# Table ids held twice, as they are and less one, broadcast from a scratch in DRAM, with one comparison for two chunks of a one-hot

**Profile.** How to read it: one execution, slowest core, us unless ns; L and a number is a source line. 1 busy time by engine, 2 the same in 40 slices (tenths; PEclk the granted TensorE clock), 3 DMA queues, 4 the chain that set the end, 5 groups by cost and what they waited for, 6 DMA issues and landing times.

```text
span 114.6 us, 3552 instructions
## 1 busy us (share of the span) xinstructions
PE 102.1 (89%) x1508; PEld 82.0 (72%) x1508; DVE 63.3 (55%) x152; ACT 59.4 (52%) x89; POOL 64.8 (57%) x68
## 2 busy tenths in 40 slices
PE   4999799999999999899899776989869989996990
PEld 4986587876887665585678655988767879785960
DVE  3099999999999979999940080162000820009101
ACT  4049899999999997699930223022102243200310
POOL 3778778677777777787877767767740000000000
PEclk9999999999999999999999999999999999999999
DMA  1899998598799999731112212211220000000000
GB/s 57 226 345 389 388 387 281 164 350 243 174 357 335 262 277 294 258 97 52 46 46 73 53 46 56 69 47 46 63 57 6 6 3 0 6 6 0 6 0 1
DMA packets 7278, 15.95 MB, mean 139 GB/s; under 512 B 1726, under 2 KB 2494, under 8 KB 7262
## 3 DMA queue, kind: packets, MB, share of 16 engines
q1 hardware_dynamic: 5342, 11.79, 31.6%
q0 software_dynamic: 1920, 3.94, 12.6%
HBM read 15.72 MB, written 0.00 MB: 137 GB/s over the span
## 4 chain that ended last, share of the span: by engine, by line
PE 73%; DVE 6%; DMA 6%; ACT 5%; issue 5%; SPq 2%; DVEq 0%; ACTq 0%
PE GP L509 13%; PE GP L513 11%; PE GP L574 10%; PE L L603 8%; PE L L652 7%; PE TP L561 6%; DMA idp<-in_ids_picked 6%; PE L L509 4%; PE L L513 4%; DVE hot L468 3%; PE L L598 3%; PE GP L633 2%; PE L L539 2%; DVE lo L452 2%; ACT dist L353 1%
## 5 line engine op out<-in xcount | busy, mean ns | idle before, releaser
L265 POOL DMA_INDIRECT rows<-in_tbl,idx x60 | 64.0, 1066 | 19.1 <-issue 18.0
L468 DVE TENSOR_SCALAR hot<-idp,key 128x512 fp32r<-128x512 int32 x76 | 36.6, 498 | 7.1 <-DMA idp<-in_ids_picked 4.3
L509 PE MATMUL GP<-hot,hi 128*128 128x512 f32 x70 | 28.2, 419 | 1.5 <-ACT hot L358 0.6
L513 PE MATMUL GP<-hot,lo 128*128 128x512 f32 x70 | 26.4, 393 | 0.0
L408 DVE STREAM_TRANSPOSE G<-GP 128x672 f32<-128x672 f32 (+3 forms) x16 | 7.1, 484 | 32.6 <-PE GP L574 32.6
L509 PEld LDWEIGHTS GP<-hot,hi 128*128 128x128 f32 x70 | 13.0, 187 | 9.5 <-DVE hot L468 2.5
L452 DVE TENSOR_TENSOR lo<-raw,hi 128x384 fp32r<-128x384 f32 (+2 forms) x33 | 17.5, 538 | 0.0
L273 ACT ACTIVATE hi<-raw 128x1024 fp32r<-128x1024 f32 (+2 forms) x12 | 12.8, 1064 | 7.0 <-DMA raw<-in_tbl 7.0
L574 PE MATMUL GP<-ET 128*27 128x27 f32 x1024 | 12.8, 192 | 2.8 <-issue 2.8
L574 PEld LDWEIGHTS GP<-ET 128*27 128x27 f32 x1024 | 10.6, 104 | 5.8 <-issue 4.2
L353 ACT ACTIVATE dist<-idp,key 128x512 f32<-128x512 int32 x20 | 14.5, 724 | 0.5
(11 more groups left out here) (52 smaller groups left out, 84.6 us busy)
## 6 DMA issues: line engine op xcount, KB each, us to landing
raw<-in_tbl SPq DMA_DIRECT2D x6, 512.0 KB, 6.7
idp<-in_ids_picked SPq DMA_DIRECT2D x11, 256.0 KB, 7.9
raw<-in_tbl SPq DMA_DIRECT2D x4, 640.0 KB, 7.0
rows<-in_tbl,idx POOLq DMA_INDIRECT x60, 5.2
wp<-in_w_pairs SPq DMA_DIRECT2D x1, 702.0 KB
raw<-in_tbl SPq DMA_DIRECT2D x2, 256.0 KB, 5.0
wd<-in_w_dense SPq DMA_DIRECT2D x1, 512.0 KB, 8.3
w2s<-in_W_top SPq DMA_DIRECT2D x1, 512.0 KB, 13.8
```

Of the source, the lines that this page charges most:

```text
L265: pool.indirect_dma_start(out=rows[:, t % ROW_TILES, k, :], out_offset=None, in_=tables[f], in_offset=bass.IndirectOffsetOnAxis(ap=idx[:, ...
L468: nc.vector.tensor_scalar(hot[:, q % RING, :], row, key[:, kind(j), c:c + 1], None, ALU.is_equal).then_inc(s_hot[1], 1)
L509: nc.tensor.matmul(bank_of(j)[:, 0:n], hi[:, b, c, :], hot[:, (used(j) + c) % RING, 0:n], start=c == 0, stop=False)
L513: nc.tensor.matmul(bank_of(j)[:, 0:n], lo[:, b, c, :], hot[:, (used(j) + c) % RING, 0:n], start=False, stop=c == CH[j] - 1).then_inc(s_use ...
```

**Timings so far.**

- time, median of 3 runs: 116.73 us (115.69 to 119.47)
- the profiled execution, its own time: 116.47 us
- its span in the profile: 114.6 us
- PE busy: 102.1 us (89%), 1508 matmuls
- DVE busy: 63.3 us (55%)
- ACT busy: 59.4 us (52%)
- POOL busy: 64.8 us (57%)
- ScalarE for one one-hot of 512 columns: Abs 724 ns, Relu 634 ns
- ScalarE, a copy of 1024 columns: 1060 ns
- SyncE's queue: 11.79 MB, 31.6% of the 16 DMA engines' span
- a broadcast of ids, 256 KB: 7.9 us from issue to landing (median of 11)
- DMA moved: 15.95 MB in 7278 packets, 139 GB/s over the span

**Computes.**

```python
e = jnp.stack([tbl_f[ids[:, f]] for f in range(26)], axis=1)   # 26 embedding rows of 128 per sample
sd = jnp.einsum('bfd,bd->bf', e, dense)                        # dense: 512 x 128
ss = jnp.einsum('bfd,bgd->bfg', e, e)
pairs = ss[:, iu, ju]                                          # upper triangle
h = jnp.concatenate([dense, sd, pairs, dense], axis=1)
h = jnp.maximum(h @ W_top1 + b_top1, 0.0)                      # 607 x 512
h = jnp.maximum(h @ W_top2 + b_top2, 0.0)                      # 512 x 256
y = h @ W_top3                                                 # 256 x 1
```

**Patch.** The ids of the eleven tables are also loaded once into 11 partitions; VectorE makes a copy less one; both copies are stored to a scratch `ids2` in DRAM. From there each table's ids are broadcast as 2 x 512 on every partition (tables 1 to 10; table 0 keeps its 512 from the input). The key of chunk c+1 is the key of chunk c plus one, so comparing the ids with key c gives chunk c, and comparing the ids less one with key c gives chunk c+1: one operation of 1024 columns makes two neighbouring one-hots, on VectorE and (Abs, Relu) on ScalarE. ScalarE has the last two chunks of every table from 1 on. The ids have three buffers instead of four, and the dense weights are loaded into `h1T` instead of a tile of their own.

```diff
-ACT_CHUNKS = ((), (0, 1), (6, 7), (3, 7), (6, 7), (3, 7), (6, 7), (4, 9), (4, 9), (4, 9), (4, 9))
-SPACED = (0, 3, 4)
+ACT_CHUNKS = tuple(() if j == 0 else (ch - 2, ch - 1) for j, ch in enumerate(CH))
+IDS = 3
-        idp = sb("idp", [P, BUF, T, P], i32)
+        idp = sb("idp", [P, IDS, 2, T, P], i32)
-        dist = sb("dist", [P, NT])
+        dist = sb("dist", [P, 2, NT])
-        wd = sb("wd", [P, 2, H1])
+        ids2 = nc.dram_tensor("ids2", [NP, 2, NT], i32, kind="Internal").ap()
...
         def load_ids(queue, j):
+            if j == 0:
+                queue.dma_start(idp[:, 0, 0, :, :]..., ids_picked[0:1, :, :]....to_broadcast([P, NT])
+                                ).then_inc(s_idp[0], 16)
+                return
+            queue.dma_start(idp[:, j % IDS, :, :, :].rearrange("k s t p -> k (s t p)"),
+                            ids2[j:j + 1, :, :].rearrange("a s n -> a (s n)").to_broadcast([P, 2 * NT])
+                            ).then_inc(s_idp[j % IDS], 16)
...
             sp.dma_start(idx[:, :, :], ids.rearrange("(p t) f -> p t f", t=T)).then_inc(s_ids, 16)
+            sp.dma_start(idp[0:NP, IDS - 1, 0, :, :], ids_picked).then_inc(s_some, 16)
...
             def next_ids(j):
                 for e in range(2):
-                    sp.wait_ge(s_hot[e], built(e, j - BUF, CH[j - BUF] - 1))
+                    if built(e, j - IDS, CH[j - IDS] - 1):
+                        sp.wait_ge(s_hot[e], built(e, j - IDS, CH[j - IDS] - 1))
                 load_ids(sp, j)
...
-            for j in range(1, BUF):
-                load_table(sp, j)
-                load_ids(sp, j)
+            load_table(sp, 1)
+            sp.wait_ge(s_less, 1)
+            sp.dma_start(ids2, idp[0:NP, IDS - 1, :, :, :]...).then_inc(s_ids2, 16)
+            load_table(sp, 2)
+            sp.wait_ge(s_ids2, 16)
+            load_ids(sp, 1)
+            load_table(sp, 3)
+            load_ids(sp, 2)
             sp.dma_start(xr[:, :, :], x.rearrange("(p t) d -> p t d", t=T)).then_inc(s_xr, 16)
-            next_ids(BUF)
-            next_table(BUF)
-            next_table(BUF + 1)
-            for j in range(BUF + 2, NP):
+            for j in range(BUF, NP):
                 next_table(j)
                 next_ids(j - 1)
...
# ScalarE, for c in range(0, CH[j], 2)
-                    nc.scalar.activation(dist[:, :], idp[:, j % BUF, :, :]..., ACT.Abs,
+                    nc.scalar.activation(dist[:, :, :]..., idp[:, j % IDS, :, :, :]..., ACT.Abs,
                                          bias=key[:, kind(j), c:c + 1], scale=-1.0).then_inc(s_dist, 1)
...
-                    nc.scalar.activation(hot[:, q % RING, :], dist[:, :], ACT.Relu,
+                    nc.scalar.activation(hot[:, q % RING:q % RING + 2, :]..., dist[:, :, :]..., ACT.Relu,
...
# VectorE, w = 1 for table 0 and 2 for the others, for c in range(0, CH[j], w)
-                    if j > 0 and made not in (0, *(m + 1 for m in SPACED)):
-                        dve.wait_ge(s_hot[1], built(1, j, c) - 1)
-                    nc.vector.tensor_scalar(hot[:, q % RING, :], row, key[:, kind(j), c:c + 1], None,
-                                            ALU.is_equal).then_inc(s_hot[1], 1)
-                    if made in SPACED and SPACED.index(made) < len(los):
-                        split_lo(*los[SPACED.index(made)])
+                    nc.vector.tensor_scalar(hot[:, q % RING:q % RING + w, :]..., idp[:, j % IDS, 0:w, :, :]...,
+                                            key[:, kind(j), c:c + 1], None, ALU.is_equal).then_inc(s_hot[1], 1)
+                    if los:
+                        split_lo(*los.pop(0))
...
+            dve.wait_ge(s_some, 16)
+            nc.vector.tensor_scalar(idp[0:NP, IDS - 1, 1, :, :], idp[0:NP, IDS - 1, 0, :, :], -1.0, None,
+                                    ALU.add).then_inc(s_less, 1)
```

More of the change, by code:

```diff
@@ L121, in dlrm_kernel @@
         s_key = sem("s_key")
-        s_raw = [[sem(f"s_raw{b}"), sem(f"s_idp{b}")] for b in range(BUF)]
+        s_raw = [sem(f"s_raw{b}") for b in range(BUF)]
+        s_idp = [sem(f"s_idp{b}") for b in range(IDS)]
+        s_some = sem("s_some")
+        s_less = sem("s_less")
+        s_ids2 = sem("s_ids2")
         s_half = sem("s_half")
@@ L184, in builder, with width @@
             return 0 if c in ACT_CHUNKS[j] else 1
+        def width(j):
+            return 1 if j == 0 else 2
         def built(e, j, c):
-            return sum(len([b for b in range(CH[i]) if builder(i, b) == e and (i < j or b <= c)]) for i in range(j + 1))
+            return sum(len([b for b in range(0, CH[i], width(i)) if builder(i, b) == e and (i < j or b <= c)])
+                       for i in range(j + 1))
         def kind(j):
@@ L198, in load_table @@
             queue.dma_start(raw[:, j % BUF, 0:CH[j], :],
-                            tables[PICKED[j]].rearrange("(p c) d -> p c d", p=P)).then_inc(s_raw[j % BUF][0], 16)
+                            tables[PICKED[j]].rearrange("(p c) d -> p c d", p=P)).then_inc(s_raw[j % BUF], 16)
         def load_ids(queue, j):
-            queue.dma_start(idp[:, j % BUF, :, :].rearrange("k t p -> k (t p)"),
-                            ids_picked[j:j + 1, :, :].rearrange("a t p -> a (t p)").to_broadcast([P, NT])
-                            ).then_inc(s_raw[j % BUF][1], 16)
+            if j == 0:
+                queue.dma_start(idp[:, 0, 0, :, :].rearrange("k t p -> k (t p)"),
+                                ids_picked[0:1, :, :].rearrange("a t p -> a (t p)").to_broadcast([P, NT])
+                                ).then_inc(s_idp[0], 16)
[3 more added lines that the diff above has]
+                            ).then_inc(s_idp[j % IDS], 16)
         @block.sync
@@ L224, in _ @@
             first = tables[PICKED[0]].rearrange("(p c) d -> p c d", p=P)
-            sp.dma_start(raw[:, 0, 0:half, :], first[:, 0:half, :]).then_inc(s_raw[0][0], 16)
+            sp.dma_start(raw[:, 0, 0:half, :], first[:, 0:half, :]).then_inc(s_raw[0], 16)
             sp.dma_start(raw[:, 0, half:CH[0], :], first[:, half:CH[0], :]).then_inc(s_half, 16)
-            for j in range(1, BUF):
-                load_table(sp, j)
-                load_ids(sp, j)
+            load_table(sp, 1)
+            sp.wait_ge(s_less, 1)
+            sp.dma_start(ids2, idp[0:NP, IDS - 1, :, :, :].rearrange("j s t p -> j s (t p)")).then_inc(s_ids2, 16)
+            load_table(sp, 2)
[3 more added lines that the diff above has]
+            load_ids(sp, 2)
             sp.dma_start(xr[:, :, :], x.rearrange("(p t) d -> p t d", t=T)).then_inc(s_xr, 16)
-            next_ids(BUF)
-            next_table(BUF)
-            next_table(BUF + 1)
-            for j in range(BUF + 2, NP):
+            for j in range(BUF, NP):
                 next_table(j)
@@ L237, in _ @@
                 if j == NP - 3:
-                    sp.dma_start(wd[:, :, :], w_dense.rearrange("a k n -> k a n")).then_inc(s_wd, 16)
+                    sp.dma_start(h1T[:, :, :, :].rearrange("k a c p -> k a (c p)"), w_dense.rearrange("a k n -> k a n")).then_inc(s_wd, 16)
                     sp.dma_start(xT[:, :, :], x_t).then_inc(s_x, 16)
@@ L312, in split_hi @@
             def split_hi(j):
-                act.wait_ge(s_raw[j % BUF][0], 16 * (j // BUF + 1))
+                act.wait_ge(s_raw[j % BUF], 16 * (j // BUF + 1))
                 if j >= SPLITS:
@@ L341, in one_hot @@
             def one_hot(j):
-                act.wait_ge(s_raw[j % BUF][1], 16 * (j // BUF + 1))
+                act.wait_ge(s_idp[j % IDS], 16 * (j // IDS + 1))
                 if j == 1:
                     act.wait_ge(s_key, len(set(CH)) + 1)
-                for c in range(CH[j]):
+                for c in range(0, CH[j], 2):
                     q = used(j) + c
@@ L352, in one_hot @@
                         act.wait_ge(s_hot[0], b - 1)
-                    nc.scalar.activation(dist[:, :], idp[:, j % BUF, :, :].rearrange("k t p -> k (t p)"), ACT.Abs,
+                    nc.scalar.activation(dist[:, :, :].rearrange("k s n -> k (s n)"),
+                                         idp[:, j % IDS, :, :, :].rearrange("k s t p -> k (s t p)"), ACT.Abs,
                                          bias=key[:, kind(j), c:c + 1], scale=-1.0).then_inc(s_dist, 1)
                     act.wait_ge(s_dist, b)
-                    if q >= RING:
-                        act.wait_ge(s_used, q - RING + 1)
-                    nc.scalar.activation(hot[:, q % RING, :], dist[:, :], ACT.Relu,
+                    if q + 1 >= RING:
+                        act.wait_ge(s_used, q - RING + 2)
+                    nc.scalar.activation(hot[:, q % RING:q % RING + 2, :].rearrange("k s n -> k (s n)"),
+                                         dist[:, :, :].rearrange("k s n -> k (s n)"), ACT.Relu,
                                          bias=1.0, scale=-1.0).then_inc(s_hot[0], 1)
@@ L455, in one_hot @@
             def one_hot(j, los=()):
-                dve.wait_ge(s_raw[j % BUF][1], 16 * (j // BUF + 1))
```

(29 more changed lines are left out.)

**Forecast.** The supply of one-hots from VectorE and ScalarE was taken to bind from 10 to 40 us, then TensorE; -3.5 + 1 + 1 = -1.5 us gave 115.2 us, range 111.8 to 120.0.

**Effect.** Slower: a run takes 3.0% more time than it did.

The changed kernel takes 119.49 us (median of 4 runs, 118.36 to 120.89) against 116.21 us (115.15 to 119.47); the ratio is 1.0305, 95% interval 1.0225 to 1.0384. Executions of one kernel fall into faster and slower ones (the kernel before took 114.78 to 119.40 us in 19 of them), and the ratios and intervals here compare the faster ones alone, while medians take all. The profiled execution is the fastest of the four, 118.36 us with a span of 116.5 us, against 116.47 us of the profiled execution before, so the two traces hold 1.9 us of the loss.

The account below looks back on a forecast made before the run.

Parts of the forecast that it names:

- faster look-ups: TensorE from table 1 on: some 210 matmuls and transposes need about 43 us instead of 46.5, -3.5 us.
- the late ids of table 1: Start of table 1: ids land at about 12 us instead of 9.7, so TensorE starts about 1 us later.
- stall for later ids: Broadcasts in busy queues: 2.6 MB more, each must land within some 8.5 us; 1 us of stall allowed.
- wider operations are cheaper: One-hots: VectorE pairs 0.75 to 0.85 us against 1.0, saving 5 to 8 us; ScalarE saves 5 us.
- TensorE then binds: Look-ups from table 1 on: TensorE, at 47 matmuls in 10 us, replaces the one-hot supply as the bound.
- The strongest way named for a loss: Queues bind: broadcasts take 11 us, tables wait about 0.7 us each, kernel 121 us; slower by over 2%: 0.28.

**Why the prediction was wrong.**

Forecast were 115.2 us, a gain of 1.5 us, as the sum of three terms: -3.5 us from faster look-ups, +1 us for the late ids of table 1, +1 us of stall for later ids. Measured were 119.49 us against 116.21, a loss of 3%. The first of the two costs is the step that failed.

**The main cause is the late start, and it was mis-sized.** The prediction let the ids of table 1 land at about 12 us and TensorE begin the table 1 us late. In the trace they land at 14.15 us, 4.5 us later than before: the store of 44 KB to the scratch took 5.1 us, and the broadcast that had to wait for it 5.6 us. The store was issued at 3.45 us behind loads of the first tables that landed at 6.91, 7.62 and 8.91 us, while a load of 52 KB issued ahead of everything landed in 1.8 us; so it is likely the queue that made the store long, though no run takes the loads away. TensorE began the table 3.9 us late, 15.07 instead of 11.21 us. Then came a cost that the prediction did not have: TensorE had stood idle for 3.5 us, its granted clock fell to 0.50 (1.2 of 2.4 GHz), and the next matmuls came 0.43 us apart instead of 0.23. By table 2 it was 5.8 us behind. Two runs show that this is the cause: put into the kernel before, the late start makes the loss, and taken out of the changed kernel, it takes the loss away. The kernel before with nothing but its ids sent through the scratch took 121.22 us against 117.15. The changed kernel with the ids of table 1 straight from the input, its one-hots made one chunk at a time, took 116.73 us, 1.000 (0.989 to 1.011) times the kernel before, with no fall of the clock. With idle TensorE filled by 24 transposes the clock stayed at 1.00 and table 1 took 4.5 us instead of 6.9, so 2.4 us of the delay are the clock's. The Trainium skill, "TensorE: Matmul & The Clock Gate", section "Wait — 56ns, not 53.3ns?", gives 426.7 ns from start to start for 512 columns at the lower level and 215.7 ns at the upper; the trace has 0.43 and 0.23 us, so it agrees at the lower level and is a little slower at the upper.

**That wider operations are cheaper was right.** Forecast were 0.75 to 0.85 us for a pair on VectorE; 832 ns were measured, against 996 for two singles. All one-hots cost VectorE 31.4 us instead of 36.6 and ScalarE 22.1 instead of 27.2: 5 us each, where 5 to 8 and 5 were forecast. The shorter ones show the split: 483 ns, the middle value for 512 columns, and 736 to 759 ns, which 13 of the 34 pairs took, are 0.5 ns apart per column, so nearly half of the single was fixed. (The mean of 832 is higher mostly because 12 pairs took 940 to 948 ns; no run shows why.) The Trainium skill, "VectorE: DVE Perf Modes", section "Mode 2×_2P — use both read ports for one tensor", has it that an operation with a single source in SBUF gives two results a cycle, fp32 too, and one with two tensors can't; the trace agrees: the splits, with two sources, cost 1.0 ns per column (412 ns for 256, 673 for 512), twice the 0.5 of the comparisons.

**That TensorE then binds was right; that the size came out was partly luck.** It took 48, 49 and 47 matmuls from 20 to 50 us, and tables 2 to 8 went 3.2 us faster than before; -3.5 us were forecast for all tables. But that term was added up wrongly: 210 matmuls and transposes at the 47 in 10 us that it names take 44.7 us and not 43, which would have made the gain 1.8 us. TensorE was faster than assumed, 49 in 10 us where nothing waited, and 210 at that pace take 42.9 us.

**The stall for the ids was seen, and it hides more than it costs.** Forecast was 1 us, from broadcasts that must land within 8.5 us. In the changed kernel they took 7.3 us (median), but those of tables 8, 9 and 10 took 9.6, 12.9 and 10.8. Of what tables 9 and 10 could have gained the changed kernel lost 1.3 us (9.98 us, against 8.70 where no wait stood). But it also caps every repair of the start: with the ids of table 1 direct, TensorE reached table 8 3.5 us earlier than in the changed kernel (42.98 instead of 46.52 us) and then waited for the ids of table 9, which landed 15 us after issue, at 49.5 us (in an execution of 117.94 us, longer than that kernel's median). The gain of the wide operations from table 2 to 8 was gone (+0.1 instead of -3.2 us), 2.5 us of it in table 8, the last before those ids. Behind it stand the queues: busy 96% and more from 5 to 50 us. Halving the broadcasts, with the late start kept and the odd chunks' one-hots left out, brought 115.7 us, level with the kernel before (0.997 times, 0.991 to 1.003), of which 1.3 us came in tables 9 and 10; moving 1.47 MB of weights behind the ids, together with the direct ids of table 1, brought 112.95 us, 0.972 (0.961 to 0.984) times the kernel before. That is 3.7 us at the first product. Whether all of it is the gain of the wide operations isn't shown, because the kernel before also has the weights ahead of its last ids: there the ids of table 9 took 13.3 us, and the split of table 10 waited 1.5 us for its table. The weights were not moved in it.

**The sum at the first pair product** (the first matmul behind the look-ups), from the traces: +5.8 us to table 2, -3.2 us in tables 2 to 8, -1.1 us in tables 9 and 10, together +1.5 us (61.53 against 60.01 us). Forecast was +1 - 3.5 + 1 = -1.5 us. The first term is the one that turned the sign. The strongest way named for a loss, that each broadcast takes 11 us, every table waits and the gains never show, is not what happened: the gains showed in tables 2 to 8, and behind table 1 VectorE waited for the ids of tables 8 and 9 alone.

**What stays open.** The trace holds 1.9 of the 3.3 us between the medians, since the profiled execution is the fastest of the four. With direct ids of table 1 and halved broadcasts the look-ups ended 2.9 us before those of the kernel before, but the time was 116.69 us (115.02 to 119.52). In its trace 2.0 us of the lead are lost behind the first product; of these, 0.9 us are longer gaps of TensorE between the products for which the profile shows no cause (4.3 against 3.45 us), and the rest was not found. Three things were not tried: moving the weights alone, with the late start kept; moving them in the kernel before; and giving the changed kernel its fourth buffer of ids back. The last is a rival for the late ids of table 9: with three buffers their broadcast was issued at 37.62 us, with four, in the kernel before, at 34.18.

**What to carry to other kernels.**

A detour ahead of the first use (load, compute, store, load again) can't be priced by the size of its transfers where the queues are full. Price it by what they queue behind and, if TensorE runs dry meanwhile, by the clock that it comes back at; keep the first tiles on the direct path and let the detour serve the later ones. When an engine gets faster, its loads are wanted sooner: look which transfers that nobody waits for stand ahead of them in the same queue, and move those back. Costs can cover each other, so a repair that brings nothing may still be needed: the direct ids of table 1 alone gave 0%, with the weights moved as well -2.8%.

**What the runs showed of the hardware that was not expected.**

The granted clock falls at a different moment behind much the same gap: TensorE had its hole from about 11.6 to 15 us in the changed kernel and the clock was at 0.50 from 15 to 21 us; with broadcasts of 256 KB instead of 512 it was there from 15 to 18 us; in the kernel before with its ids sent through the scratch (hole to 14.46 us) it fell only in the stretch from 16 to 17 us and was back at 20. Much the same gap was thus followed by 3 to 6 us at the lower level. With 24 transposes that nobody reads in the gap the clock stayed at 1.00.

A store of 44 KB to DRAM, issued at 3.45 us, took 5.10 us to land, and one of 22 KB, issued at the same moment in that other kernel, 4.73 us. That is as long as the broadcasts of more than ten times their bytes that came behind them (5.58 and 4.71 us). A load of 52 KB that the same queue was given first of all, at 0.74 us, took 1.8 us.
